# A two-layer graph network on one core: five stages in one block joined by semaphores, with earlier gathers, deeper output buffers and statistics' sums in PSUM

### What is the reference?

```python
def layer0(x, src, dst, edge_weight, ...):           # 8 heads of 16
    k, q, v = x @ Wk.T + bk, x @ Wq.T + bq, x @ Wv.T + bv
    att = ((q[dst] + edge_weight * rel_att) * k[src]).sum(-1) / sqrt(16)
    val = einsum('ehd,hdk->ehk', v[src], rel_msg)
    w = softmax of att over the edges of one dst
    return relu(segment_sum(w * val, dst))
def layer1(x, norm, src, dst, rel, ...):             # 32 relations, 8 bases
    xr = einsum('ni,rio->nro', x, einsum('rb,bio->rio', w_rel_coef, w_bases))
    score = leaky((xr[src, rel] + xr[dst, rel]) @ att_l)
    e = softmax of score over the edges of one dst
    ft = segment_sum(e * xr[src, rel], dst) * norm + w_bias + x @ w_loop
    ft = gamma * (ft - mean(ft, 0)) / sqrt(var(ft, 0) + 1e-5) + beta
    return relu(ft)
x = layernorm(x + layer0(x))
x = layernorm(x + layer1(x))
```

### What does the change do?

All five functions add their programs to one block; a function begins on each engine when semaphores say that what it takes over is there. Semaphores of the first two functions are cleared by GpSimd in turn 14 of `flow1`; the others at the end. `flow0`'s gathers wait only for the index lists, its TensorE program for the biases in parts (made earlier in `setup` than before), its VectorE program for the end of `setup`. To save space, temporaries of `setup` lie in `rows`. `output` has eight slots for x1 and delta, no hardware loops, and another form of the layer norm's statistics: five operations as before, whose sums lie in PSUM.

```diff
...
@@ -217,28 +219,34 @@
         logits_fix = sb("logits_fix", [P, BASES])
 
         dst_logits = sb("dst_logits", [P, T, BASES])
-        m = dict(locals())
-        setup(nc, m)
-        flow0(nc, m)
-        m["gram_sb"] = sb("gram_sb", [P, D + 1])
-        m["xd_sb"] = sb("xd_sb", [D, D])
-        m["dd_sb"] = sb("dd_sb", [D, D + 1])
-        flow1(nc, m)
-        centre(nc, m)
-        output(nc, m)
-
-
-@contextmanager
-def phase_sems(nc):
-
-    made = []
-
-    def sem(name):
-        made.append(nc.alloc_semaphore(name))
-        return made[-1]
-    yield sem
-    nc.clear_and_free_semaphores(made)
-    nc.all_engine_barrier()
+        first_sems, later_sems = Semaphores(nc), Semaphores(nc)
+        with nc.Block() as block:
+            m = dict(locals())
+            with ExitStack() as c:
+                setup(nc, m, c)
+                flow0(nc, m)
+            m["gram_sb"] = sb("gram_sb", [P, D + 1])
+            m["xd_sb"] = sb("xd_sb", [D, D])
+            m["dd_sb"] = sb("dd_sb", [D, D + 1])
+            flow1(nc, m)
+            centre(nc, m)
+            output(nc, m)
+        later_sems.clear()
+        nc.all_engine_barrier()
+
+
+class Semaphores:
+
+
+    def __init__(self, nc):
+        self.nc, self.made = nc, []
+
+    def __call__(self, name):
+        self.made.append(self.nc.alloc_semaphore(name))
+        return self.made[-1]
+
+    def clear(self):
+        self.nc.clear_and_free_semaphores(self.made)
 
 
 def row_stats_steps(nc, st, part, np, x, n):
...
+        base_tmp = rows[:, T - 20:T - 12, :].rearrange("p t d -> p (t d)")
+        att_all = rows[:, T - 36, :]
+        ps = only_here.enter_context(nc.psum_tensor("ps_setup", [P, 3, 512], F32))
...
+        s_setup = m["s_setup"] = sem("s_setup")
+        m["s_pool_done"] = s_pool_done
...
@@ -412,6 +420,7 @@
 
             link(ts(t0[:, 0:T], dst_x[:, 1:T + 1], float(NODES - 1), None, ALU.min))
             link(cp(gather_idx[:, :, G:2 * G], t0[:, 0:T].rearrange("p (g j) -> p g j", j=G)))
+            m["index_ready"] = s_dve, link.n
             link(tt(equal[:, :], dst_x[:, 0:T + 1], dst_x[:, 1:T + 2], ALU.is_equal))
             nc.vector.memset(cont[:, 0:1], 0.0)
             cp(cont[:, 1:T], equal[:, 1:T])
@@ -454,6 +463,14 @@
             link(ts(t0[:, :], t0[:, :], float(NODES), None, ALU.add))
             link(cp(scatter_idx[:, 0:T + 1], t0[:, :]))
             dve.wait_ge(s_pool_done, 1)
+            dve.wait_ge(s_mm, 1)
+            cp(att_all[:, :], ps[:, 0, 0:D])
+            cp(m["wkv_sb"][:, D:2 * D], ps[:, 1, 0:D])
+            link(cp(bias3[:, 1, :], ps[0:3, 2, 0:D]))
+            t = (split_f, split_b)
+            split3(nc, m, link, m["bkv_parts"][:, :], bias3[:, 0:2, :].rearrange("p a d -> p (a d)"), t)
+            split3(nc, m, link, m["bq_parts"][:, :], bias3[:, 2, :], t)
+            m["parts_ready"] = s_dve, link.n
             cp(m["iota_rel"][:, :], iota_i[:, :])
             cp(part[:, 1:2], part_i[:, :])
             link(cp(t1[:, 0:T], step_i[:, :]))
@@ -471,18 +488,12 @@
             for q in range(2):
                 ts(pen_same[q][:, :], same[q][:, :], -1.0, FAR, ALU.add, ALU.mult)
 
-            dve.wait_ge(s_mm, 1)
             link(tt(base_tmp[:, :].rearrange("i (b o) -> i b o", b=BASES),
                     bases[:, :].rearrange("i (b o) -> i b o", b=BASES),
-                    ps[:, 0, 0:D].unsqueeze(1).to_broadcast([D, BASES, D]), ALU.mult))
+                    att_all[:, :].unsqueeze(1).to_broadcast([D, BASES, D]), ALU.mult))
             nc.vector.tensor_reduce(m["base_att"][:, :], base_tmp[:, :].rearrange("i (b o) -> i b o", b=BASES),
-                                    AX.X, ALU.add)
-
-            cp(m["wkv_sb"][:, D:2 * D], ps[:, 1, 0:D])
-            link(cp(bias3[:, 1, :], ps[0:3, 2, 0:D]))
-            t = (split_f, split_b)
-            split3(nc, m, link, m["bkv_parts"][:, :], bias3[:, 0:2, :].rearrange("p a d -> p (a d)"), t)
-            split3(nc, m, link, m["bq_parts"][:, :], bias3[:, 2, :], t)
+                                    AX.X, ALU.add).then_inc(s_setup, 1)
+
 
         @block.tensor
...
@@ -663,6 +676,8 @@
 
         @block.gpsimd
         def _(pool):
+            s_index, index_ready = m["index_ready"]
+            pool.wait_ge(s_index, index_ready)
             for i in range(NG):
                 s, u = i % 2, i // 2
                 for e, landed in enumerate((src_in, dst_in)):
...
@@ -847,6 +863,8 @@
                                                    ident[:, :])
                 last.then_inc(s_all, 1)
 
+            s_parts, parts_ready = m["parts_ready"]
+            pe.wait_ge(s_parts, parts_ready)
             turn_ends(0)
             for i in range(LAST_TURN + 1):
                 if i + 1 < NG:
...
@@ -1191,6 +1209,7 @@
                     mark.wait(step_done)
                     finish().then_inc(stats_ready, 1)
 
+            dve.wait_ge(m["s_setup"], 1)
             degree_begin()
             for d in range(LEAD):
                 x_measure(d)
...
@@ -1327,9 +1350,17 @@
                     pool.wait_ge(summed, G * (g + 1))
                     for j in range(G):
                         scatter(G * g + j)
+            pool.wait_ge(s_fix0, 1)
+            pool.wait_ge(cleared0, 16 * NG)
             for i in range(NG):
                 if i >= 4:
                     pool.wait_ge(turned[i % 2], i // 2 - 1)
+                if i == RENEW_AT:
+                    pool.wait_ge(turned_sb[0], 1)
+                    pool.wait_ge(summed, 1)
+                    pool.wait_ge(x_in[0], 16)
+                    m["first_sems"].clear()
+                    nc.gpsimd.memset(m["scrap"][:, :], 0.0).then_inc(renewed, 1)
                 for j in range(G):
                     nc.gpsimd.indirect_dma_start(
                         out=ends[:, i % 4, j, :], out_offset=None, in_=m["x1_table"][:, :],
...
@@ -1365,8 +1396,10 @@
                 sp.wait_ge(summed, G * (g + 1))
                 sp.dma_start(m["sums_table"][:, 1 + G * g:1 + G * g + G, :], turn_of(g)).then_inc(kept[g % 4], 16)
 
+            sp.wait_ge(s_fix0, 1)
             sp.dma_start(bases_sb[:, 0:BASES * D].rearrange("i (b o) -> i b o", b=BASES),
                          m["w_bases"].rearrange("b i o -> i b o")).then_inc(s_bases, 16)
+            sp.wait_ge(sent0, 16 * (T + 1))
             for i in range(NG + 3):
                 if i < NG:
                     load_x(i)
...
@@ -1688,10 +1723,13 @@
                         weights_begin(PIECE_ENDS.index(i))
 
             logits_at = {}
+            dve.wait_ge(s_fix0, 1)
             cp(bases_sb[:, BASES * D:BASES * D + BASES], m["base_att"][:, :])
             nc.vector.memset(xg[:, 0, :, D:D + 1], 1.0)
             nc.vector.memset(xg[:, 1, :, D:D + 1], 1.0).then_inc(s_ones, 1)
             opening()
+            dve.wait_ge(sent0, 16 * (T + 1))
+            dve.wait_ge(saved0, 16 * (NG + 1))
             for i in range(NG):
                 body(i)
             join(NG - 1, G - 1)
...
         @block.vector
         def _(dve):
             link = Chain(dve, s_dve)
             ts, tt, stt = nc.vector.tensor_scalar, nc.vector.tensor_tensor, nc.vector.scalar_tensor_tensor
+            dve.wait_ge(m["renewed"], 1)
+            dve.wait_ge(m["s_stats_sb"], 1)
             ts(mean_d[:, :], m["dd_sb"][:, D:D + 1], 1.0 / NODES, None, ALU.mult)
             ts(mean_x[:, :], m["gram_sb"][:, D:D + 1], 1.0 / NODES, None, ALU.mult).then_inc(s_mean, 1)
...
+def output_stats_steps(nc, st, part, diff, var, x, n):
+
+    tt, stt = nc.vector.tensor_tensor, nc.vector.scalar_tensor_tensor
+    halves = st.rearrange("p n (h k) -> p n k h", h=2)
+
+    def rows(a, b):
+        for j in range(a, b):
+            last = nc.vector.bn_stats(st[:, j, :], x[:, j, :])
+        return last
+
+    def sums():
+        return nc.vector.tensor_reduce(part[:, 0:2, :].rearrange("p k n -> p n k"), halves[:, :, 1:3, :], AX.X, ALU.add)
+
+    def differences():
+        stt(diff, st[:, :, 4], -2.0, part[:, 0, :], ALU.mult, ALU.add)
+        return stt(part[:, 2, :], st[:, :, 4], -2.0, part[:, 0, :], ALU.mult, ALU.add)
+
+    def square():
+        return stt(diff, diff, D / 4.0, part[:, 2, :], ALU.mult, ALU.mult)
+
+    def finish():
+        return tt(var, diff, part[:, 1, :], ALU.add)
+    return rows, sums, differences, square, finish
+
+
 def output(nc, m):
 
...
-        x1, delta, z, y = space(0, 4), space(1, 4), space(2, 4), space(3, 4)
+        x1, delta, z, y = space(0, DEEP), space(2, DEEP), space(4, 4), space(5, 4)
...
-        mv = sb("mv", [P, 4, 3, CH])
+        diff = sb("diff", [P, 4, CH])
+        var = sb("var", [P, 4, CH])
...
+        ps_m = ps("ps_m", [P, 512])
+        mv = ps_m[:, 0:4 * CH * 3].rearrange("p (s k j) -> p s k j", s=4, k=3)
...
-                sp.wait_ge(x_used[s4], u4)
-                sp.dma_start(x1[0:t.np, s4, :, :], m["x1_table"][ds(t.g * CHUNK, t.np * CH), :]
```

(131 more changed lines are left out.)

39 lines of the change are left out of this document (21 added, 18 removed).

### What does the profiler show before the change?

The page is one execution under the profiler, slowest core; times in us unless marked ns, Lnnn a source line. Parts: engine busy times, 40 slices in busy tenths (PEclk is TensorE's granted clock), DMA queues, the critical chain, the costliest instruction groups (busy, mean ns, idle before and its releaser), DMA issues. The chain is left out here.

```text
span 1753.5 us, 27391 instructions
## 1 busy us (share of the span) xinstructions
PE 1353.9 (77%) x7117; PEld 1040.8 (59%) x7117; DVE 1352.1 (77%) x5730; ACT 851.2 (49%) x2253; POOL 1112.4 (63%) x1198
## 2 busy tenths in 40 slices
PE   1778867877877584581999999999999557877883
PEld 0555545655655474571777777777778446655662
DVE  6458667686686996982788888888899829899884
ACT  1466666544554563360333433333334316777774
POOL 3766766777777777775647676777776535544540
PEclk9888878899998555555999999999999769888885
DMA  3666767866765694462334444444434147878772
GB/s 103 200 206 216 223 196 247 264 213 209 226 213 167 213 336 154 142 218 66 91 96 137 133 140 135 137 137 137 136 114 145 61 154 237 276 258 280 264 256 87
DMA packets 215601, 316.65 MB, mean 181 GB/s; under 512 B 27002, under 2 KB 131782, under 8 KB 215472
## 3 DMA queue, kind: packets, MB, share of 16 engines
q1 hardware_dynamic: 169496, 207.29, 38.2%
q0 software_dynamic: 31488, 56.69, 10.7%
q10 hardware_dynamic: 14488, 51.22, 7.4%
HBM read 168.82 MB, written 154.13 MB: 184 GB/s over the span
## 5 line engine op out<-in xcount | busy, mean ns | idle before, releaser
L674 POOL DMA_INDIRECT gathered_f<-in_x,gather_idx x392 | 372.9, 951 | 171.4 <-issue 109.1
L1402 PE MATMUL ps_p_g<-bases_sb_g,gathered_t_g 128*128 128x384 f32 (+1 forms) x1176 | 376.7, 457 | 1.4 <-ACT gathered_t_g L1474 0.8
L1402 PEld LDWEIGHTS ps_p_g<-bases_sb_g,gathered_t_g 128*128 128x128 f32 x1176 | 208.6, 192 | 109.8 <-DVE odd_g L1634 8.5
L1319 POOL DMA_INDIRECT delta_table<-rows,scatter_idx x197 | 199.5, 1013 | 113.7 <-issue 57.5
L2021 POOL TENSOR_TENSOR rows<-rows,a_all_o 128x256 f32<-128x256 f32 x196 | 143.2, 763 | 170.9 <-DMA rows<-delta_table 147.3
L1634 DVE SCALAR_TENSOR_TENSOR even_g<-ps_p_g,coef,even_g 128x128 f32<-128x128 f32 x588 | 200.8, 341 | 65.5 <-ACT odd_g L1482 64.8
L1334 POOL DMA_INDIRECT gathered_g<-x_table,gather_idx x196 | 190.5, 972 | 93.2 <-issue 56.4
L683 POOL DMA_INDIRECT x_table<-rows,scatter_idx x197 | 202.0, 1026 | 65.1 <-issue 62.2
L1481 ACT ACTIVATE even_g<-ps_p_g,coef 128x128 f32<-128x128 f32 x196 | 72.0, 367 | 275.8 <-PE ps_p_g L1402 230.4
L1634 DVE SCALAR_TENSOR_TENSOR odd_g<-ps_p_g,coef,odd_g 128x128 f32<-128x128 f32 x588 | 198.9, 338 | 0.5 <-PE ps_p_g L1402 0.5
L781 PE MATMUL ps_t_f<-ident,gathered_f 128*128 128x128 f32 x392 | 68.3, 301 | 134.6 <-DMA gathered_f<-in_x,gather_idx 125.7
(11 more groups left out here) (350 smaller groups left out, 2960.3 us busy)
## 6 DMA issues: line engine op xcount, KB each, us to landing
sums_table<-rows SPq DMA_DIRECT2D x98, 256.0 KB
xin_f<-in_x SPq DMA_DIRECT2D x48, 512.0 KB, 4.5
x_table<-xin_f ACTq DMA_DIRECT2D x48, 512.0 KB
delta_table<-rows SPq DMA_DIRECT2D x48, 512.0 KB
xg_g<-x_table SPq DMA_DIRECT2D x48, 512.0 KB
rows<-x_table SPq DMA_DIRECT2D x48, 512.0 KB, 4.8
rows<-delta_table SPq DMA_DIRECT2D x48, 512.0 KB, 6.6
out<-rows ACTq DMA_DIRECT2D x48, 512.0 KB
```

The lines of the kernel that those rows point to most:

```text
L674: nc.gpsimd.indirect_dma_start(out=ends[:, s, e, j, :], out_offset=None, in_=m["x"][:, :], in_offset=bass.IndirectOffsetOnAxis(ap=gather_i ...
L1319: nc.gpsimd.indirect_dma_start(out=m["delta_table"][:, :], out_offset=bass.IndirectOffsetOnAxis(ap=scatter_idx[:, col:col + 1], axis=0), i ...
L1402: mm(ps_p[:, j % 2, k, 0:b - a], ends_t[:, i % 2, j * P:(j + 1) * P], bases_sb[:, a:b], start=True, stop=True).then_inc(based[k][j % 2], 1)
```

### How fast was the old version?

| what | us |
|---|---|
| median of 3 runs | 1757.31 (1752.41 to 1763.57) |
| the profiled execution's own time | 1755.36 |
| its span | 1753.5 |
| first gather of `flow0` begins | 29.20 |
| last scatter of `flow0` begins; first gather of `flow1` | 814.88; 826.00 |
| last VectorE copy of `flow1`; first VectorE instruction of `centre` | 1417.47; 1425.21 |
| first load of `output`; its first VectorE addition | 1432.71; 1446.43 |
| busy over the span | TensorE 1353.9, VectorE 1352.1, GpSimd 1112.4, ScalarE 851.2 |

### What was expected?

Different limits by stage: GpSimd's issue in the first layer, idle time at the boundaries, VectorE and then ScalarE in the output. 1757 - 21 - 12 - 2 - 25 = 1697 us, range 1675 to 1722.

### What happened to the run time?

The changed kernel takes 1731.03 us (1712.85 to 1742.95); the kernel before took 1754.86 us (1750.80 to 1763.57) beside it. The profiled execution took 1730.54 us, its span is 1728.8 us, 24.7 us less than before.

What follows compares the result with a forecast made beforehand.

Steps and rivals of the forecast that it cites:

- 25 from the output stage: Output stage, 49 turns of 6.0 us paced by VectorE: 5.5 us a turn after the change, so -25 us.
- Gathers begin at 7 us and not at 29.2, so 21 us are gained: Start of first layer: GpSimd's first gather begins at about 7 us, two slots keep it going: -21 us.
- some us: Start: deduction from the 21 us if the early turns wait for VectorE, which begins hardly sooner.
- The boundaries give 5 and 7 us: GpSimd's 10.15 us idle between layers gives -5, last scatter's landing still awaited; VectorE's 7.46 us before centring gives -7.
- Loads and the table load give 2 us: Boundary at the centring: loads and ScalarE's table load no longer wait for the centring, another -2 us.
- Straight code removes the 20.3 us at the loops' ends: Output stage: VectorE loses 20.3 us at the loop's ends, which code without loops removes.
- PSUM sums take most of 30 us of delays away: Output statistics: small VectorE operations, held up by GpSimd's scaling, lose most of about 30 us with one PSUM operand.
- ScalarE then sets 5.5 us a turn: Output stage: ScalarE becomes the limit, 257 us or 5.2 us a turn; with DMA 80% busy, 5.5 taken.
- the strongest way to a longer time: Output: transfers and scaling stretch VectorE's long additions from 0.68 to 1.2 us, early gathers only wait later: 1762 us.

### Why the time fell by 1.4% only, and where the forecast went wrong

The forecast was 1697 us: 21 us from earlier gathers, 12 from the two boundaries between functions, 2 from loads that wait no longer, 25 from the output stage. Measured were 1731.03 us against 1754.86. In the traces all that comes ahead of the output stage gave about 30 us (8.1 the start, 15.3 the boundaries, 5.7 inside the second layer, 1.3 behind the centring), and the output stage took 6 us of them back with its tail. The trace of the changed kernel is among the best up to there: seven traces of the same code begin the centring at 1396.11 to 1404.90 us, 1400.2 on average, 25 us ahead of the kernel before and not 29.

The main cause of the measured outcome: the removed block ends and the earlier openings gain some 25 to 30 us ahead of the output stage, while the output stage's pace is set by something that the change leaves in place. TensorE's granted clock there is 0.84 before and after. In 15 of 48 turns, those of more than 6.3 us, called slow here, its products run at 1.2 GHz wholly or in part, up to 2.08 us for eight and not 1.16, and such turns last 7.8 us where the others last 5.19: 15 x 2.6 = 39 us. Before, 16 turns were slow. VectorE's work in the stage fell by 9.8 us, from 250.73 to 240.96, and its idle time rose by 14.2 us. How many turns are slow varies: another trace with the same output code had 9 and took 266.4 us for its 48 turns, so that the profiled stage is 4.4 us longer than before is no effect of the change. With five whole-array products a turn that nobody needs added, the clock was 0.99, one turn was slow, the 48 turns took 252.7 us in place of 288.0 and the kernel 1703.23 us in place of 1731.03. VectorE's long operations were held up by GpSimd's scaling as much as without the products (855 and 852 ns against 798 and 852).

Point by point:

- **"Gathers begin at 7 us and not at 29.2, so 21 us are gained": failed.** They do begin at 6.83 us, but the layer's last scatter came only 8.1 us earlier in the trace. GpSimd came to the 24th gather and then waited 11.27 us ahead of the 25th. Its slot is freed by TensorE, which waits for a copy on ScalarE; that stands behind three normalisations of x with factors from VectorE, which is no sooner through with the setup (the copy began at 47.04 us, before at 47.65). With the gathers held until the setup's end the second layer began at 818 us, against 809.9 to 817.2, 813 on average, in the seven traces with early ones, so the start is worth some 5 us and not 21. The forecast had named this wait as a deduction of "some us" and never sized it.
- **"The boundaries give 5 and 7 us": right in mechanism, too small.** The first gave 8.0 us: of 10.15 us of idle only the scatter's landing stayed, 2.15 us. The second gave 7.3 us. A further 5.7 us came inside the second layer, of which 2.9 up to VectorE's first product (13.2 us behind the first gather before, 10.3 after); what brought them isn't shown.
- **"Loads and the table load give 2 us": about right, 1.3 us.** The first load is issued 0.8 us ahead of the centring's first instruction, where before it came 7.5 us behind it, but ScalarE's table load still follows a wait of 21.52 us for the variance.
- **"Straight code removes the 20.3 us at the loops' ends": wrong.** The profile's word for that idle time was "issue", and the forecast made loop ends of it. The kernel before, with its output in straight code, took 1755.77 us, a ratio of 1.0017 (0.9992 to 1.0042), and still showed 23.5 us of it. In the kernel before, the longest of them, 6.0 us, stands behind a load for which TensorE had waited 4.80 us, and the others of over 0.5 us behind products at the low clock, up to 2.08 us for eight. With some 10 us put down to TensorE inside the turns, VectorE waited some 30 us there before and 45.0 us after the change.
- **"PSUM sums take most of 30 us of delays away": right as a mechanism, but partly given back.** Small operations went from up to 384 ns to 153 to 166 ns, while the two relu operations of 128x512, with both operands in SBUF, went from 690 and 702 ns to 798 and 852. With the sums put back in SBUF the kernel took 1751.69 us, 17 to 21 us more, so this part did pay; its one trace, of the fastest execution, doesn't show where. The Trainium skill, page "GPSIMD Engine Reference", section "1. Specifications", states that GpSimd shares its SBUF interfaces with VectorE and contends with instructions that have two SBUF inputs. The traces agree: one of the relu operations took 852 ns with GpSimd's scaling and 683 ns without it.
- **"ScalarE then sets 5.5 us a turn": never reached.** The fast turns were shorter, 5.19 us, and with the clock held up all 48 averaged 5.26 us. Nor did the turns before last 6.0 us: 283.6 us for 48 are 5.91, so that even 5.5 us a turn would have given 20 us and not 25. The step that failed is that turns were taken to be alike, and TensorE's clock has no term in the forecast: the average is a mix, of 5.2 and 7.3 us before and of 5.2 and 7.8 us after, and with 9.8 us of work taken off VectorE there were still 15 slow turns, against 16.
- **The collisions of eight slots' loads and of GpSimd's scaling with VectorE's long operations, named as the strongest way to a longer time,** came, but not as large as feared (852 ns on average and not 1.2 us). They are a second cause only. With GpSimd's scaling left out the kernel took 1694.60 us and the stage 246.1 us with 4 slow turns, and the relu operations 680 and 683 ns. With it left out and VectorE's turn made as long again by another addition it took 1704.64 us, also with 4 slow turns. So it isn't the length that the collisions add which brings the slow turns. With the five products the collisions stayed and the slow turns went.

The Trainium skill, page "TensorE: Matmul & The Clock Gate", section "A second HAM failure mode: psum-queue depth-cycling", describes a bf16 kernel where TensorE "micro-idles between MM groups frequently enough" that its clock moves between the two levels. This trace agrees in so far as its clock moves between them with short stops of TensorE in each turn: 15 slow turns of 48 at a granted clock of 0.84.

What stays open: why just GpSimd's scaling brings the clock down. In one fall of the changed kernel TensorE had stopped for 1.69 and 1.63 us in two turns, while in the four turns ahead it had stopped for 1.05 to 1.42 us with no fall. In the kernel without the scaling but with one more addition a turn it fell behind a stop of 1.55 us, and TensorE's waits for ScalarE were nearly as long in sum as in the changed kernel (58.5 and 63.2 us), at 4 slow turns and not 15. That is a description, not a proof. The eight slots weren't shown to change the time: with four the kernel took 1736.57 us, and the intervals overlap (0.9803 to 0.9983 against 0.9801 to 0.987); with four a wait of TensorE for a load, 3.02 us, is still there near the end, as one of 4.80 us was before the change; with eight none is. Each kernel has one trace, and the same output code had 9 slow turns in one and 15 in another, so what small changes are worth in this stage can't be told from these traces.

### What carries over to other kernels?

Don't read a stage's average turn as its pace: list the turns, and if they come in two lengths, look at the durations of the same matmuls in both before costing any work on the other engines. Idle time put down to "issue" on a consumer may be a wait for a slow producer or for that producer's load, so look at what ended just before it. An earlier start is worth only what the slowest of the engines behind it can begin earlier, so follow the first full buffer to the instruction that frees it.

### What did the runs show of the hardware that was not expected?

- More matmuls made the kernel faster: five products of 128x128 by 128 a turn took the granted clock from 0.84 to 0.99 and 28 us off the whole by the medians (ratio to the kernel before 0.9735 and not 0.9835). Three more products with 3 rows and 512 columns a turn didn't do it, though TensorE was busy for 256.4 of 280 us with them (clock 0.85).
- TensorE fell to the low clock after turns in which it had worked at 2.4 GHz with but one stop of 1.63 or 1.69 us in each.
- The same output code took 266.4 and 288.0 us in two traces, with 9 and 15 slow turns, and with four slots 287.2 us, with 17.
- What GpSimd's scaling adds to VectorE's time follows the place of the operands: one operation of the statistics (128x8) took 363 ns with both operands in SBUF and 153 ns with one in PSUM, under the same scaling.
